# Decoder layer pair, stage 1: where VectorE scales the first head's probabilities, and where TensorE projects the second tile's values

## The chip, the cores and the metric

The kernel runs as one program on the 8 cores of one Trainium2 chip. Each core has TensorE (matrix products, PE in the rows; PEld is its weight load), VectorE (DVE), ScalarE (ACT), GpSimd (POOL) and SyncE (SP), which issues the transfers. The engines run side by side and wait for one another through semaphores. The time is device microseconds (us) of the slowest core. The cores exchange nothing; each computes its own rows.

## The reference, cut to what matters

Two decoder layers of three sublayers each, on x of shape 4 x 256 x 256. Only the first sublayer is touched:

```python
q = einsum('bpd,hde->bphe', x, W_Q) + b_Q        # 16 heads of 128
k = einsum('bpd,hde->bphe', x, W_K) + b_K
v = einsum('bpd,hde->bphe', x, W_V) + b_V
scores = einsum('bqhe,bkhe->bhqk', q, k) / sqrt(128)
attn = softmax(where(causal, scores, IGNORE), axis=-1)
z = einsum('bkhe,bhqk->bqhe', v, attn)
out = einsum('bqhe,hed->bqd', z, W_O) + b_O
x = layernorm(x + out)
# then cross attention, a second causal attention, and the second layer with its experts
```

## The kernel before, in words

Each core holds 256 tokens as two tiles of 128 rows: the first half of a sequence, which serves as keys, and the half that the core owns. Six stages run one after the other, one for each sublayer; stage 1, `self_attention`, is the one that changes. Every engine has a program of its own, in which the order of the instructions is written out by hand; an engine takes its instructions strictly in that order.

Stage 1 loops over 16 heads `h`. On TensorE, one round of the loop at L446 issues the scores of head `h` (`scores`, L399 for the first tile and L400 for the second), then queries and keys of head `h + 1` (`project`: L371 for heads 0 and 1, L375 from head 2), then for some heads the values of one tile for four heads (`values(g, t)`: L389 for the first four heads, L384 later), the output product of head `h - 3` (`project_out`, L431), the weighted values of head `h - 2` (`weigh`, L420 and L421) and the transposes of the probabilities of head `h - 1` (`turn_probs`, L409).

ScalarE takes queries and keys of a head out of PSUM (`keep_qk`, L478 and L480), which the next `scores` waits for through `qk_ready`. It also computes the exponentials (`exps`, L493), takes out the first tile's values (L487) and the turned probabilities (L500). VectorE adds the mask and finds the row maxima (`maxima`, L530), scales the probabilities by the reciprocal row sums (`normalise`, L536 and L539), takes out the second tile's values (`keep_v`, L523) and adds the bias to z (`keep_z`, L547 and L550).

Heads 0 and 1 are projected in plain fp32 from weights as loaded. From head 2 on, each weight chunk is split into two rounded parts: VectorE rounds it (`splits.vector`, the cast at L167), then GpSimd subtracts the rounded part from the original (`splits.gpsimd`, L172) and signals `lo_ready`. `project(2)` waits for the first of these subtractions. Chunks 0, 1 and 2 of the splits are the query and key weights of heads 2 and 3, those of heads 4 and 5, and the output weights of heads 0 to 3.

Weights arrive in a ring of eight slots of 512 KB, filled by SyncE in a fixed order (L116); a slot is loaded again when what it held has been read. The chunk of value weights of the first four heads is released by the second call of `values`, that of the first split by the first subtraction.

Of the kernel before, what the change touches and what calls it, by code (L numbers as in the profile page):

```python
# [25 lines left out]
TILES = 2  # L26
OWN = 1
TOK = TILES * P
HEADS = 16
# [3 lines left out]
QUAD = BANK // HD  # L33
# [22 lines left out]
def tile_cols(t):  # L56
    return slice(t * P, (t + 1) * P)
# [245 lines left out]
def self_attention(st, sem, d):  # L303
# [52 lines left out]
    def tensor(pe):  # L356
        def project(h):
            s = h % 2
            if h < 2:
                pe.wait_ge(*ring.arrival("sa_first", h))  # L360
            elif s == 0:
                pe.wait_ge(*splits.arrival("sa_qk", h // 2))
            if h >= 2:

                pe.wait_ge(qk_ready, h - 1)
            for r in range(2):
                dst = proj[s][:, r * TOK:(r + 1) * TOK]
                if h < 2:
                    w = ring.weights("sa_first", h, 2, DC, HD)
                    for c in range(DC):  # L370
                        last = pe.matmul(dst, w[:, r, c, :], st.xT[:, c, :], start=c == 0, stop=c == DC - 1)  # L371
                    continue
                w = splits.parts("sa_qk", h // 2, 2, 2, DC, HD)
                for c, k, m, first, end in passes():
                    last = pe.matmul(dst, w[:, k, s, r, c, :], xs[:, m, c, :], start=first, stop=end)  # L375
            last.then_inc(projected, 1)

        def values(g, t):
            pe.wait_ge(*(splits if g else ring).arrival("sa_wv", g))
            if g:  # L380
                pe.wait_ge((v0_ready, v1_ready)[t], g)
                w = splits.parts("sa_wv", g, DC, BANK)
                for c, k, m, first, end in passes():
                    last = pe.matmul(vbank[t][:, :], xs[:, k, c, tile_cols(t)], w[:, m, c, :], start=first,  # L384
                                     stop=end)
            else:
                w = ring.weights("sa_wv", 0, DC, BANK)
                for c in range(DC):
                    last = pe.matmul(vbank[t][:, :], st.xT[:, c, tile_cols(t)], w[:, c, :], start=c == 0,  # L389
                                     stop=c == DC - 1)  # L390
            last.then_inc(v_projected, 1)

        def scores(h):
            s = h % 2
            pe.wait_ge(qk_ready, h + 1)
            if h:

                pe.wait_ge(max_ready, 2 * h)
            pe.matmul(score[:, rows[0]], qT[s][:, tile_cols(0)], kT[s][:, tile_cols(0)], start=True, stop=True)  # L399
            pe.matmul(score[:, rows[1]], qT[s][:, tile_cols(1)], kT[s][:, :], start=True,  # L400
                      stop=True).then_inc(scored, 1)

        def turn_probs(h):
            s = h % 2
            pe.wait_ge(probs_ready, h + 1)
            if h:
                pe.wait_ge(probsT_ready, h)
            for j in range(3):
                last = pe.transpose(turn[:, tile_cols(j)], probs[s][:, tile_cols(j)], st.ident[:])  # L409
            last.then_inc(turned, 1)  # L410
# [13 lines left out]
        def project_out(h):  # L424
            if h % QUAD == 0:
                pe.wait_ge(*splits.arrival("sa_wo", h // QUAD))
            w = splits.parts("sa_wo", h // QUAD, QUAD, DM)
            pe.wait_ge(z_ready, h + 1)
            for t in range(TILES):
                for k, m in PASSES:  # L430
                    last = pe.matmul(out[:, t * DM:(t + 1) * DM], zs[h % 2][:, k, tile_cols(t)], w[:, m, h % QUAD, :],  # L431
                                     start=h == 0 and t == 0 and (k, m) == PASSES[0],
                                     stop=h == HEADS - 1 and t == TILES - 1 and (k, m) == PASSES[-1])
                if h == HEADS - 1:
                    last.then_inc(n.out_ready, 1)
            if h < HEADS - 1:
                last.then_inc(out_done, 1)
# [8 lines left out]
        for h in range(HEADS + 3):  # L446
            if h < HEADS:
                scores(h)
            if h + 1 < HEADS:
                if h == 1:  # L450
                    pe.wait_ge(st.xs_lo, 1)
                project(h + 1)
            if h == HEADS - 1:
                st.project_context_keys(pe)
            if h == HEADS:
                st.project_context_values(pe)
            if h < HEADS and h % QUAD < TILES:
                values(h // QUAD, h % QUAD)
            if h == HEADS + 1:
                st.turn_context_values(pe)  # L460
            if h >= 3:
                project_out(h - 3)
            if 2 <= h < HEADS + 2:
                weigh(h - 2)
            if h == 1:
                pe.wait_ge(st.ident_loaded, 16)
            if 1 <= h <= HEADS:
                turn_probs(h - 1)
            if h == HEADS + 1:
                for g in range(2):  # L470
                    st.fold_context_values(pe, g)
# [46 lines left out]
    def vector(dve):  # L518
        def keep_v(g):
            dve.wait_ge(v_projected, 2 * g + 2)  # L520
            if g >= 2:
                dve.wait_ge(z_done, QUAD * (g - 1))
            dve.tensor_copy(v[g % 2][:, 1, :], vbank[1][:, :]).then_inc(v1_ready, 1)  # L523

        def maxima(h):
            dve.wait_ge(scored, h + 1)
            if h >= 2:
                dve.wait_ge(turned, h - 1)
            for t in range(TILES):
                dve.tensor_tensor_reduce(probs[h % 2][:, rows[t]], score[:, rows[t]], st.mask[:, rows[t]], -1.0,  # L530
                                         LARGEST, ALU.add, ALU.min, negmax[h % 2][:, t:t + 1]).then_inc(max_ready, 1)

        def normalise(h):
            s = h % 2
            dve.wait_ge(exp_ready, TILES * h + TILES)
            dve.reciprocal(rinv[s][:, :], rowsum[s][:, :]).then_inc(rinv_ready, 1)  # L536
            dve.wait_ge(rinv_ready, h + 1)
            for t in range(TILES):
                last = dve.tensor_scalar(probs[s][:, rows[t]], probs[s][:, rows[t]], rinv[s][:, t:t + 1], None,  # L539
                                         ALU.mult)  # L540
            last.then_inc(probs_ready, 1)

        def keep_z(h):
            dve.wait_ge(z_done, h + 1)
            if h >= 2:
                dve.wait_ge(out_done, h - 1)
            dve.tensor_scalar(zs[h % 2][:, 0, :], zbank[:, 0:TOK], bias[:, 2, h:h + 1], None,  # L547
                              ALU.add).then_inc(z_hi, 1)
            dve.wait_ge(z_hi, h + 1)
            dve.scalar_tensor_tensor(zs[h % 2][:, 1, :], zbank[:, 0:TOK], bias[:, 2, h:h + 1], zs[h % 2][:, 0, :],  # L550
                                     ALU.add, ALU.subtract).then_inc(z_ready, 1)

        dve.wait_ge(st.bias_loaded, 16)
        dve.tensor_scalar(bias[:, 0, :], bias[:, 0, :], ATT_SCALE, None, ALU.mult).then_inc(bq_ready, 1)
        dve.wait_ge(st.xs_hi, 1)
        dve.tensor_tensor(xs[:, 1, :, :], st.xT[:, :, :], xs[:, 0, :, :], ALU.subtract).then_inc(st.xs_lo, 1)
        for h in range(HEADS + 2):
            if h < HEADS:
                maxima(h)
                if h == 0:  # L560
                    splits.vector(dve, 0)
                normalise(h)
            if h in (5, 6):
                t = h - 5
                dve.wait_ge(st.x_loaded, 32)
                dve.tensor_tensor(st.x[:, t, :], st.x[:, t, :], bo[:, :], ALU.add)
            if h == 0:
                splits.vector(dve, 1)
            elif h < HEADS - 3:
                splits.vector(dve, h + 1)  # L570
            elif h > HEADS - 3 and h < HEADS + 1:
                splits.vector(dve, h)
            if h < HEADS and h % QUAD == 1:
                keep_v(h // QUAD)
            if h >= 2:
                keep_z(h - 2)
            if h == HEADS:
                st.square_context_keys(dve)
        st.normalise_context_keys(dve)
        n.vector(dve)  # L580

    def gpsimd(pool):
# [3 lines left out]
        n.gpsimd(pool)  # L586

    return Programs(tensor, scalar, vector, gpsimd), n


# [1596 lines left out]
```

## Time and profile before

| what | value |
|---|---|
| median of the three runs shown | 260.42 us (250.76 to 267.64) |
| the profiled execution | 251.4 us |
| its span on the slowest core, core 2 | 249.6 us |
| spans of the other cores | 246.3 to 248.1 us |
| TensorE busy | 227.6 us, 91% of the span |
| VectorE, ScalarE, GpSimd busy | 60%, 52%, 36% of the span |

The span runs from a core's first to its last instruction; the execution's time is that of the slowest core with what lies around the span. The share of a busy engine is a mean over six stages, so what a change in stage 1 is worth has to be read in the stretch of stage 1 where it acts, and on the core that ends last.

### The profile page before, as it was taken

The numbers are of one execution on the slowest core, as the hardware profiler recorded it, in microseconds if no ns is written. First come the engines' busy times: TensorE is split into PE (matmuls) and PEld (weight loads), VectorE is DVE, ScalarE is ACT, GpSimd is POOL, SyncE is SP. The second block draws the span as 40 slices with busy tenths as digits, with TensorE's granted clock in tenths as the row PEclk, the third lists the DMA queues.
The fourth block names the chain that finished last, engine by engine and source line by source line (L and its number), as shares of the span: only waits on it lengthen the run. The fifth ranks groups of instructions, "written<-read, shape, count | busy, mean of one in ns | idle before, by whom it ended". The sixth has DMA issues, their size and how long they took to land.

```text
span 249.6 us, 4151 instructions; the slowest of 8 cores (246.3 to 249.6 us)
## 1 busy us (share of the span) xinstructions
PE 227.6 (91%) x1386; PEld 179.5 (72%) x1386; DVE 150.5 (60%) x457; ACT 130.6 (52%) x414; POOL 90.6 (36%) x62
## 2 busy tenths in 40 slices
PE   5799999999999999899868999799979898899992
PEld 1577999999997666788644865458647666699991
DVE  0186767657657685657955586449968575633122
ACT  3146644646645344888562477433271697685230
POOL 1065735655523721732403000019305000399900
PEclk9689999999999999999999999999999999999999
DMA  6998899652520420096002500059759259920000
GB/s 102 326 302 297 175 295 313 146 156 84 162 95 1 164 88 1 3 300 249 1 1 61 194 0 0 3 204 275 261 186 324 120 186 299 347 120 3 0 0 21
DMA packets 10677, 36.59 MB, mean 147 GB/s; under 512 B 2080, under 2 KB 2976, under 8 KB 9504
## 3 DMA queue, kind: packets, MB, share of 16 engines
q1 hardware_dynamic: 10656, 36.33, 45.8%
q8 instruction: 11, 0.18, 0.3%
q14 instruction: 10, 0.08, 0.1%
HBM read 36.19 MB, written 0.13 MB: 146 GB/s over the span
## 4 chain that ended last, share of the span: by engine, by line
PE 62%; issue 12%; POOL 9%; DVE 8%; ACT 5%; DMA 2%; POOLq 0%; SPq 0%; ACTq 0%; DVEq 0%
PE bank L375 8%; POOL rounded L1808 8%; PE banks4to L431 5%; PE bank L719 4%; PE bank L384 3%; PE banks4to L400 3%; PE banks4to L1441 3%; PE banks4to L420 3%; PE bank L371 2%; PE banks4to L1269 2%; PE banks4to L735 2%; DMA ring<-in_sa_qk 2%; PE banks4to L1457 2%; PE banks4to L409 2%; PE banks4to L399 2%
## 5 line engine op out<-in xcount | busy, mean ns | idle before, releaser
L172 POOL TENSOR_TENSOR rounded<-ring,rounded 128x1024 fp32r<-128x1024 f32 x18 | 42.8, 2379 | 45.3 <-DVE rounded L167 45.3
L278 POOL TENSOR_TENSOR rstd<-vareps,minus_half 128x1 f32<-128x1 f32 x8 | 4.6, 577 | 69.8 <-DVE vareps L258 43.4
L375 PE MATMUL bank<-xs,rounded 128*128 128x256 f32 x168 | 25.0, 298 | 0.0
L375 PEld LDWEIGHTS bank<-xs,rounded 128*128 128x128 f32 x168 | 22.1, 191 | 0.7
L493 ACT ACTIVATE area_a<-area_a 128x128 f32<-128x128 f32 (+1 forms) x32 | 14.3, 449 | 10.1 <-DVE area_a L530 10.1
L500 ACT ACTIVATE area_a<-banks4to 128x384 f32<-128x384 f32 x16 | 7.9, 491 | 20.2 <-PE banks4to L409 20.1
L1940 DVE SCALAR_TENSOR_TENSOR area_c<-banks4to,area_c 128x96 f32<-128x96 f32 x32 | 8.0, 312 | 16.7 <-ACT area_c L1897 16.7
L1808 POOL TENSOR_TENSOR rounded<-area_a,rounded 128x768 fp32r<-128x768 f32 x10 | 18.0, 1841 | 0.0
L922 POOL TENSOR_TENSOR area_b<-area_b,minus_half 128x4 f32<-128x4 f32 x8 | 8.1, 1009 | 19.5 <-DVE area_b L870 19.3
L431 PEld LDWEIGHTS banks4to<-rounded 128*128 128x128 f32 x96 | 12.9, 190 | 3.0 <-DVE rounded L550 0.9
L431 PE MATMUL banks4to<-rounded 128*128 128x256 f32 x96 | 14.5, 287 | 0.4 <-DVE rounded L550 0.4
L719 PE MATMUL bank<-rounded,xs 128*128 128x512 f32 x48 | 12.8, 406 | 0.4 <-issue 0.4
L530 DVE CUSTOM_DVE_ANT_0 area_a<-banks4to,masks 128x128 f32<-128x128 f32 (+1 forms) x32 | 10.2, 355 | 4.9 <-PE banks4to L400 4.8
L547 DVE TENSOR_SCALAR rounded<-banks4to,sa_bias 128x256 fp32r<-128x256 f32 x16 | 7.7, 483 | 8.8 <-PE banks4to L421 8.5
L167 DVE CAST rounded<-ring 128x1024 fp32r<-128x1024 f32 x18 | 13.0, 722 | 0.0
L478 ACT ACTIVATE area_a<-bank,sa_bias 128x256 f32<-128x256 f32 x16 | 7.6, 474 | 8.0 <-PE bank L371 6.7
L809 ACT ACTIVATE area_b<-area_b 128x64 f32<-128x64 f32 x32 | 10.7, 342 | 1.3 <-DVE area_b L883 1.3
L539 DVE TENSOR_SCALAR area_a<-area_a 128x128 f32<-128x128 f32 (+1 forms) x32 | 10.8, 378 | 0.6
L1858 PE MATMUL bank<-rounded,xs 128*128 128x384 f32 x48 | 10.8, 360 | 0.1
L400 PE MATMUL banks4to<-area_a 128*128 128x256 f32 x32 | 10.0, 396 | 0.0
L719 PEld LDWEIGHTS bank<-rounded,xs 128*128 128x128 f32 x48 | 8.5, 188 | 2.1 <-issue 0.6
L735 PEld LDWEIGHTS banks4to<-area_a,area_b 128*128 128x128 f32 x64 | 8.2, 191 | 2.4 <-ACT area_b L800 1.8
(262 smaller groups left out, 576.2 us busy)
## 6 DMA issues: line engine op xcount, KB each, us to landing
area_a<-in_ex_w SPq DMA_DIRECT2D x5, 1152.0 KB, 14.7
ring<-in_fa_wqo SPq DMA_DIRECT2D x8, 512.0 KB, 7.3
ring<-in_sa_qk SPq DMA_DIRECT2D x7, 512.0 KB, 10.6
area_b<-in_ex_w SPq DMA_DIRECT2D x3, 1152.0 KB, 10.2
ring<-in_sa_wv SPq DMA_DIRECT2D x4, 512.0 KB, 8.8
ring<-in_sa_wo SPq DMA_DIRECT2D x4, 512.0 KB, 9.9
ring<-in_ca_wq SPq DMA_DIRECT2D x4, 512.0 KB, 3.8
ring<-in_ca_wo SPq DMA_DIRECT2D x4, 512.0 KB, 3.2
```

What stands on the lines that cost most here:

```text
L167: dve.tensor_copy(self.slots[s][:, 0, :], self.ring.weights(name, index, SLOT)).then_inc(self.hi_ready, 1)
L172: pool.tensor_tensor(self.slots[s][:, 1, :], self.ring.weights(name, index, SLOT), self.slots[s][:, 0, :], ALU.subtract).then_inc(self.lo_ ...
L375: last = pe.matmul(dst, w[:, k, s, r, c, :], xs[:, m, c, :], start=first, stop=end)
L400: pe.matmul(score[:, rows[1]], qT[s][:, tile_cols(1)], kT[s][:, :], start=True, stop=True).then_inc(scored, 1)
L431: last = pe.matmul(out[:, t * DM:(t + 1) * DM], zs[h % 2][:, k, tile_cols(t)], w[:, m, h % QUAD, :], start=h == 0 and t == 0 and (k, m) == ...
L493: act.activation(probs[s][:, rows[t]], probs[s][:, rows[t]], ACT.Exp, bias=negmax[s][:, t:t + 1], scale=-1.0, accum_out=rowsum[s][:, t:t + ...
L539: last = dve.tensor_scalar(probs[s][:, rows[t]], probs[s][:, rows[t]], rinv[s][:, t:t + 1], None, ALU.mult)
L719: last = pe.matmul(qbank[t][:, :], xs[:, k, c, tile_cols(t)], w[:, m, c, :], start=first, stop=end)
L735: last = pe.matmul(scorebank[:, tile_cols(j)], qT[i % 2][:, j, :], kT[:, i // TILES, :], start=True, stop=True)
L809: last = act.activation(probs[s][:, j, :], cells[s][:, j, :], ACT.Exp, bias=negmax[s][:, j:j + 1], accum_out=rowsum[s][:, j:j + 1])
L1808: engine.tensor_tensor(self.part(i, 1), self.raw(i), self.part(i, 0), ALU.subtract).then_inc(self.arrival(i)[0], 1)
L1858: last = pe.matmul(bank[g % 2][:, 0:WIDTH], xs[:, k, c, :], w[m][:, c, :], start=first, stop=end)
```

## The change

Two orders change; no instruction is added or removed. On TensorE, the values of the second tile for the first four heads, `values(0, 1)`, are issued in round 1 ahead of `project(2)` instead of behind it. On VectorE, `normalise(0)` is issued ahead of the first cast of the splits instead of behind it.

```diff
         for h in range(HEADS + 3):
             if h < HEADS:
                 scores(h)
+            if h == 1:
+                values(0, 1)
+                pe.wait_ge(st.xs_lo, 1)
             if h + 1 < HEADS:
-                if h == 1:
-                    pe.wait_ge(st.xs_lo, 1)
                 project(h + 1)
             if h == HEADS - 1:
                 st.project_context_keys(pe)
             if h == HEADS:
                 st.project_context_values(pe)
-            if h < HEADS and h % QUAD < TILES:
+            if h < HEADS and h % QUAD < TILES and h != 1:
                 values(h // QUAD, h % QUAD)
...
         for h in range(HEADS + 2):
             if h < HEADS:
                 maxima(h)
+                normalise(h)
                 if h == 0:
                     splits.vector(dve, 0)
-                normalise(h)
```

## Rows read from the trace of the kernel before

**Rows 1.** The page, busy time of each engine.

```profile
PE 227.6 (91%) x1386; PEld 179.5 (72%) x1386; DVE 150.5 (60%) x457; ACT 130.6 (52%) x414; POOL 90.6 (36%) x62
```

**Rows 2.** Spans and mean granted clock of three of the eight cores.

```profile
core 0: 248.0 us, clock 1.000
...
core 2: 249.6 us, clock 0.986
...
core 5: 247.0 us, clock 1.000
```

**Rows 3.** Timeline, `scores(2)` on cores 0, 2 and 5: start, us, engine, line.

```profile
19.33 0.39 PE L399 MATMUL banks4to<-area_a 128*128 128x128 f32 x2
...
21.03 0.39 PE L399 MATMUL banks4to<-area_a 128*128 128x128 f32 x2
...
18.39 0.39 PE L399 MATMUL banks4to<-area_a 128*128 128x128 f32 x2
```

**Rows 4.** Chain of work that ended last, core 2, rounds 1 to 3: start, us.

```profile
17.73 1.42 PE bank L375 x12
19.15 1.72 PE bank L389 x4
20.87 0.33 PE banks4to L409 x3
21.20 0.22 PE banks4to L399 x2
21.42 0.43 PE banks4to L400 x2
21.85 1.43 PE bank L375 x12
...
24.27 0.44 PE banks4to L399 x2
24.71 0.43 PE banks4to L400 x2
```

**Rows 5.** Timeline, core 2, round 2's `keep_qk(3)` and the weight load behind it.

```profile
23.33 0.47 ACT L478 ACTIVATE area_a<-bank,sa_bias 128x256 f32<-128x256 f32 x1
...
23.70 0.47 ACT L480 ACTIVATE area_a<-bank,sa_bias 128x256 f32<-128x256 f32 x1
...
24.22 0.30 PEld L399 LDWEIGHTS banks4to<-area_a 128*128 128x128 f32 x2 [0.18 <-ACT area_a L480]
```

**Rows 6.** Timeline, core 2, VectorE and GpSimd around the first cast, and later scaling.

```profile
13.03 0.69 DVE L167 CAST rounded<-ring 128x1024 fp32r<-128x1024 f32 x1
...
13.79 2.35 POOL L172 TENSOR_TENSOR rounded<-ring,rounded 128x1024 fp32r<-128x1024 f32 x1 [12.42 <-DVE rounded L167]
...
14.02 2.47 DVE L539 TENSOR_SCALAR area_a<-area_a 128x128 f32<-128x128 f32 x2
...
16.41 0.68 DVE L167 CAST rounded<-ring 128x1024 fp32r<-128x1024 f32 x1
...
23.45 0.55 DVE L539 TENSOR_SCALAR area_a<-area_a 128x128 f32<-128x128 f32 x2
```

**Rows 7.** Timeline, core 5: `project(2)`, and the subtraction that it waits for.

```profile
14.84 1.67 PE L375 MATMUL bank<-xs,rounded 128*128 128x256 f32 x12 [1.82 <-issue]
...
12.40 2.34 POOL L172 TENSOR_TENSOR rounded<-ring,rounded 128x1024 fp32r<-128x1024 f32 x1 [11.03 <-DVE rounded L167]
```

**Rows 8.** Busy time by stretch, core 2: stretch, us, PE, PEld, DVE, ACT, POOL, PEclk, DMA.

```profile
5.00:6.00 1.00, 0.00 (x0) 0.00 (x0) 0.00 (x0) 0.00 (x0) 0.00 (x0) 1.00 0.70 98
...
7.00:8.00 1.00, 1.00 (x5) 0.90 (x6) 0.16 (x2) 0.00 (x0) 0.00 (x0) 0.95 0.97 371
8.00:9.00 1.00, 1.00 (x4) 0.82 (x3) 0.61 (x2) 0.00 (x0) 0.00 (x0) 0.50 0.98 365
...
14.00:15.00 1.00, 1.00 (x5) 0.81 (x4) 0.98 (x1) 0.00 (x0) 1.00 (x1) 0.63 0.96 254
```

## Prediction

> **What bounds the kernel now.** I read the page first: TensorE is busy for 91% of the span [rows 1], so TensorE's order of work sets the pace, and an edit on VectorE counts only where TensorE waits for it. The view of the cores comes next, because the time is that of the slowest core: core 2 ends last, with 249.6 us against 248.0 on core 0 and 247.0 on core 5 [rows 2]. Then I read the timeline of each core at the stretch that the change touches, and looked for a point from which all cores do the same. It is `scores(2)`, the first work behind both edits. It starts at 21.03 us on core 2, at 19.33 on core 0 and at 18.39 on core 5 [rows 3]. Span less that start is 228.57, 228.67 and 228.61 us. So what follows `scores(2)` is one rigid chain of about 228.6 us, whatever came before, and the question shrinks to one: when does `scores(2)` begin, on the core where it begins last?
>
> On core 2 the chain of waits is unbroken TensorE work there: `project(2)` at 17.73 us, the second tile's values at 19.15, the transposes of head 0 at 20.87, `scores(2)` at 21.20 and 21.42 [rows 4]. `project(2)` waits for nothing on this core. On core 5, whose first weights landed earlier, it does: TensorE idles 1.82 us, until the first subtraction of GpSimd, begun at 12.40 and 2.34 long, is over at 14.74, and starts `project(2)` at 14.84 [rows 7]. The same kernel thus has two kinds of cores, early ones that wait for the split and late ones that do not, and a late one ends last.
>
> **The change part by part: VectorE.** Before, the first cast starts at 13.03, GpSimd's subtraction at 13.79, and the scaling that stands behind the cast runs from 14.02 to 16.49, 2.47 us for what later takes 0.55 [rows 6]. It runs beside the subtraction, whose end at 16.14 is what it outlasts. Put ahead, it should cost 0.55: 14.02 to 14.57. The cast then starts near 14.5 in place of 13.03, since it no longer runs in the shadow of the exponentials; the subtraction follows 0.76 us behind the cast's start, as 13.79 follows 13.03, and ends near 15.3 + 2.35 = 17.6 instead of 16.14. The second cast can start near 15.1 rather than 16.41. On core 2 the split is 1.5 us later and the scaling 1.9 us earlier.
>
> Neither is on the path. The scaling is read by the transposes at 20.87 [rows 4], 4.4 us after it ends even now. The subtraction is read by `project(2)`, which after the other edit starts at 19.45, 1.8 us after 17.6. If the second cast goes ahead of the first subtraction and makes it wait until the cast ends, the subtraction is at worst one cast, 0.7 us, later [rows 6], and 1.1 us of cover is left. I cost this edit at nothing on core 2; without that cover each microsecond of lateness would be one of the end. The second subtraction follows the first on GpSimd, so it ends near 17.6 + 2.4 = 20.0 at the latest, and is wanted by `project(4)` in round 3, after the L400 of 24.71 [rows 4].
>
> The Trainium skill (SBUF — State Buffer, "Who interferes with whom") says that VectorE in a two-port mode and GpSimd share a port pair that the first to start keeps for its whole instruction while the other blocks. The row of 2.47 us against 0.55 agrees. By that rule the second cast, ready just before the subtraction, would hold it up for the rest of a cast; by the rows alone it may or may not.
>
> **TensorE.** Four products of the values, 1.72 us, go ahead of 1.42 us of `project(2)` [rows 4]. The sum of the work stays. What goes is cover: `scores(2)` needs queries and keys of head 2, which ScalarE takes out of PSUM only after `project(2)` ends. Before, 1.72 + 0.33 us of other TensorE work lay between; after, only the transposes, 0.33.
>
> The price of the uncovered step is in the rows of the next round, where the cover is also thin. `project(3)` ends at 21.85 + 1.43 = 23.28. ScalarE starts at 23.33 (0.05 later), takes until 23.70 + 0.47 = 24.17 (0.84), the weight load of the next scores starts at 24.22 (0.05) [rows 5], and L400, the second tile's scores, stands at 24.71 (0.49, for L399 with its load laid bare) [rows 4]. Together 0.05 + 0.84 + 0.05 + 0.49 = 1.43 us from the end of a projection to L400. Without that wait it is the transposes and L399, 0.33 + 0.22 = 0.55.
>
> On core 2: `scores(1)` ends at 17.73 as before; values until 19.45; `project(2)` until 20.87; L400 at 20.87 + 1.43 = 22.30, against 21.42 now. That is **0.88 us later**. ScalarE is free by then: it has finished `exps(1)`, and `keep_qk(2)` is next in its order. Behind the wait stand, on TensorE, everything of round 2; on VectorE `maxima(2)`; both belong to the rigid chain.
>
> The bounds: if the weight load hides under the transposes, the loss is 0.05 + 0.84 + 0.05 - 0.33 = 0.61; if then the 0.22 us that L399 already loses in round 3 (0.44 against 0.22 [rows 4]) also goes, because `keep_v` of VectorE comes earlier, 0.4. Above, if another such 0.22 is added, 1.1. I take 0.88, since the row that gives it is the same wait one round on.
>
> **Transfers.** No issue is added. The slot of the first value weights is released 1.4 us earlier, so its next load and those queued behind it on SyncE start up to that much earlier; the slot of the first split is released 1.5 us later, but its load is queued behind and not yet due. I take zero.
>
> **The sum.** 249.6 + 0.88 = 250.5 us of span on core 2, and with the 1.8 us that lie around the span in the profiled execution (251.4 - 249.6), 251.4 + 0.88 = **252.3 us**. That execution is 9 us under the median of the three runs shown, 260.42; the runs lie 17 us apart with one and the same program, and no step here acts on that spread.
>
> **Rivals.** *Faster: the core that ends last is one that waits.* With an idle time w ahead of `project(2)`, the change costs 0.88 - w as long as w is under 1.72. Above 0.88 it gains; on core 5, where w is 1.82, `project(2)` cannot start before 14.84, and from there L400 comes after 1.42 + 1.43 = 2.85 instead of 21.42 - 17.73 = 3.69 us: a gain of 0.84, or about 0.3 if the second cast holds up the subtraction. That gives 250.6 us if such a core is the slowest. Against it: the waiting core 5 ends 2.6 us before core 2, and a late start is both what makes a core last and what takes its wait away. Chance 0.14.
>
> *Nothing: something later takes it up.* For it: round 3 has 0.22 us of wait. Against it: the constant 228.6 us on three cores whose starts differ by 2.6 us. It gives 251.4. Chance 0.08.
>
> *Slower: TensorE's clock falls in the new gap.* Core 2's clock was at its upper level while TensorE stood idle (the stretch from 5 to 6 us has none of its work), and went to 0.50, the lower of its two levels, late in the stretch from 7 to 8; it came back within the stretch from 14 to 15 [rows 8]. By the mean clocks, 0.95 and 0.63, that is from about 7.9 to 14.7, 6.8 us at half speed, at most 3.4 us of work lost. If the gap ahead of `scores(2)`, 0.6 to 0.9 us, brought the same, the time would be 251.4 + 0.9 + 3.4 = 255.7, slower by 1.7%; beyond 2% only if the lower level lasted over 8 us. Against it: core 5 idled 1.82 us in one piece [rows 7] and kept a mean clock of 1.000 [rows 2]. The Trainium skill (TensorE: Matmul & The Clock Gate, "The HAM clock gate") says that the array's clock is set by how busy it recently was, which speaks for this rival. Chance 0.08.
>
> **How the numbers follow.** The forecast has the remaining 0.70, and its own range is 251.8 to 252.5 (0.4 to 1.1 on 251.4). The whole range takes in the gain on the fastest run shown, 250.76 - 0.84 = 249.9, and the loss on the median, 260.42 + 1.1 = 261.5. A measurement of this kernel can tell about 2%, 5 us, from no change; every case but the extreme of the clock's lies within that. Faster 0.03, same 0.92, slower 0.05.
>
> **What would show it.** Right: on the slowest core the values (L389) stand directly behind `scores(1)`, `project(2)` directly behind them, and TensorE idles about 0.9 us before L400 of `scores(2)`, released by ScalarE's L480; the first scaling takes near 0.55 us; span less start of `scores(2)` stays near 228.6. Wrong: an idle time ahead of `project(2)` on the slowest core, a first subtraction that ends after 19.4 on core 2's time, `scores(2)` that starts without waiting for ScalarE, or a lower granted clock behind the gap.

## The result, and the profile after

| | before | after |
|---|---|---|
| median of the comparison on record | 264.03 us (6 runs, 250.76 to 280.66) | 274.48 us (6 runs, 268.25 to 281.03) |
| ratio | | 1.0738, 95% interval 1.0621 to 1.0855 |
| profiled execution | 251.4 us | 268.25 us |

The prediction was 252.3 us with a range of 249.9 to 261.5: the result lies outside, far on the slow side. In every one of the eight executions listed for the changed kernel at least one pair of cores has a mean granted clock of about 0.89 or 0.83. The ratio is worked out from fast runs alone, and it sets 269.8 and 270.08 us of the changed kernel, each with a pair near 0.89 on both dies, against 250.76 and 252.01 us of the kernel before. The two medians differ by 4%, because four of the six executions of the kernel before took 260 to 281 us as well; the clocks of these four are not on record. In three further comparisons, below, the same two kernels differ by 0.3 to 0.5%.

The page of the profile after, of its slowest core, core 1: TensorE's busy time, against [rows 1], and its granted clock in 40 slices of the span.

```profile
PE 246.6 (93%) x1386; PEld 194.8 (73%) x1386; DVE 150.4 (56%) x457; ACT 130.6 (49%) x414; POOL 90.3 (34%) x62
...
PEclk9988888888888888888888888899999999999999
```

Spans and mean clocks of five cores, against [rows 2]:

```profile
core 0: 265.3 us, clock 0.887
core 1: 266.5 us, clock 0.887
core 2: 251.7 us, clock 1.000
core 3: 247.0 us, clock 1.000
core 4: 249.0 us, clock 0.999
```

Core 1 by stretches (stretch, us, then the busy time of PE, PEld, DVE, ACT and POOL, the clock, DMA), as [rows 8] for core 2 before:

```profile
15.00:16.00 1.00, 1.00 (x4) 0.38 (x2) 1.00 (x1) 0.00 (x0) 0.95 (x1) 1.00 0.91 310
16.00:17.00 1.00, 1.00 (x7) 0.75 (x6) 1.00 (x5) 0.26 (x1) 0.42 (x1) 0.86 1.01 389
17.00:18.00 1.00, 1.00 (x10) 1.00 (x9) 0.26 (x4) 0.73 (x4) 1.00 (x1) 0.81 1.05 365
174.00:176.00 2.00, 1.65 (x10) 1.28 (x10) 0.96 (x5) 1.50 (x5) 0.00 (x0) 0.81 0.00 0
176.00:178.00 2.00, 1.44 (x34) 0.75 (x32) 0.28 (x1) 0.38 (x1) 0.00 (x0) 0.98 0.04 8
```

Cores 0 and 1 are 14 to 15 us longer than core 2, and waits don't hold these: TensorE's idle time is 266.5 - 246.6 = 19.9 us of the span, where it was 249.6 - 227.6 = 22.0 before. The clock does: 0.81 from between 16 and 17 us until about 176 us. TensorE did the same 1386 products in 246.6 us instead of 227.6. On core 1 `scores(2)` starts at 19.14 us and the span ends 247.36 us later, where [rows 2, 3] have 228.6: 18.8 us more, behind both edits. That is where the time of this profiled execution went.

Core 2 of the same execution ran at the full clock by its record and shows what the edits do. TensorE, and ScalarE's `keep_qk(2)`, against [rows 4, 5] (start, us; the lines of the changed kernel are one higher from `scalar` on):

```profile
18.78 1.88 PE L389 MATMUL bank<-ring,xT 128*128 128x512 f32 x4
20.09 1.99 PE L375 MATMUL bank<-xs,rounded 128*128 128x256 f32 x12
21.92 0.49 PE L409 MATMUL banks4to<-ident,area_a 128*128 128x128 f32 x3
23.01 0.49 PE L399 MATMUL banks4to<-area_a 128*128 128x128 f32 x2 [0.60 <-ACT area_a L481]
23.33 0.60 PE L400 MATMUL banks4to<-area_a 128*128 128x256 f32 x2
...
22.12 0.47 ACT L479 ACTIVATE area_a<-bank,sa_bias 128x256 f32<-128x256 f32 x1 [1.82 <-PE bank L375]
...
22.49 0.47 ACT L481 ACTIVATE area_a<-bank,sa_bias 128x256 f32<-128x256 f32 x1
```

VectorE and GpSimd there, against [rows 6]:

```profile
14.81 0.55 DVE L540 TENSOR_SCALAR area_a<-area_a 128x128 f32<-128x128 f32 x2
15.27 1.29 DVE L167 CAST rounded<-ring 128x1024 fp32r<-128x1024 f32 x2
16.04 5.04 POOL L172 TENSOR_TENSOR rounded<-ring,rounded 128x1024 fp32r<-128x1024 f32 x2 [14.67 <-DVE rounded L167]
```

`project(2)` ends at 20.09 + 1.99 = 22.08; ScalarE starts 0.04 later, takes 0.84, and TensorE follows 0.05 later, after 0.60 us of idling behind L481. The scaling takes 0.55 us instead of 2.47. The span ends 251.7 - 23.01 = 228.69 us after the start of `scores(2)`. The steps worked out for TensorE and ScalarE are in these rows.

### The profile page after: what moved, and what is told of

Same layout as the page of the kernel before. It is cut to its first block, busy times and chain, and to the rows that moved or that the text cites. A ratio compares the mean times of both kernels' runs of the same rounds, so it can differ in the third digit from the quotient of the medians.

```text
span 266.5 us, 4151 instructions; the slowest of 8 cores (246.6 to 266.5 us)
## 1 busy us (share of the span) xinstructions
PE 246.6 (93%) x1386; PEld 194.8 (73%) x1386; DVE 150.4 (56%) x457; ACT 130.6 (49%) x414; POOL 90.3 (34%) x62
## 4 chain that ended last, share of the span: by engine, by line
PE 68%; issue 10%; POOL 8%; DVE 6%; ACT 4%; DMA 2%; POOLq 0%; SPq 0%; ACTq 0%; DVEq 0%
PE bank L375 8%; POOL rounded L1809 7%; PE banks4to L431 5%; PE bank L720 4%; PE bank L384 4%; PE banks4to L420 3%; PE banks4to L400 3%; PE banks4to L736 3%; PE banks4to L1442 3%; PE banks4to L1270 2%; PE banks4to L1024 2%; DMA ring<-in_sa_qk 2%; PE banks4to L409 2%; PE banks4to L1458 2%; PE banks4to L399 2%
## 5 line engine op out<-in xcount | busy, mean ns | idle before, releaser
L375 PE MATMUL bank<-xs,rounded 128*128 128x256 f32 x168 | 28.2, 325 | 0.0
L375 PEld LDWEIGHTS bank<-xs,rounded 128*128 128x128 f32 x168 | 25.0, 222 | 1.6 <-issue 0.5
L431 PEld LDWEIGHTS banks4to<-rounded 128*128 128x128 f32 x96 | 14.6, 219 | 3.4 <-issue 2.5
L431 PE MATMUL banks4to<-rounded 128*128 128x256 f32 x96 | 16.0, 309 | 0.3 <-DVE rounded L551 0.3
L720 PE MATMUL bank<-rounded,xs 128*128 128x512 f32 x48 | 14.5, 448 | 0.7 <-issue 0.7
L167 DVE CAST rounded<-ring 128x1024 fp32r<-128x1024 f32 x18 | 13.8, 764 | 0.9 <-DMA ring<-in_sa_qk 0.9
L720 PEld LDWEIGHTS bank<-rounded,xs 128*128 128x128 f32 x48 | 9.9, 220 | 2.5 <-issue 1.0
L736 PEld LDWEIGHTS banks4to<-area_a,area_b 128*128 128x128 f32 x64 | 9.7, 222 | 2.4 <-ACT area_b L801 1.9
L736 PE MATMUL banks4to<-area_a,area_b 128*128 128x128 f32 x64 | 10.1, 311 | 1.4 <-ACT area_b L801 1.4
L420 PE MATMUL banks4to<-area_a 128*128 128x256 f32 x32 | 11.2, 436 | 0.0
L400 PE MATMUL banks4to<-area_a 128*128 128x256 f32 x32 | 11.0, 431 | 0.0
```

The lines of the kernel that those rows point to most:

```text
L167: dve.tensor_copy(self.slots[s][:, 0, :], self.ring.weights(name, index, SLOT)).then_inc(self.hi_ready, 1)
L420: pe.matmul(zbank[:, 0:TOK], v[g % 2][:, 0, head], probsT[s][:, 0:TOK], start=True, stop=False)
L720: last = pe.matmul(qbank[t][:, :], xs[:, k, c, tile_cols(t)], w[:, m, c, :], start=first, stop=end)
L736: last = pe.matmul(scorebank[:, tile_cols(j)], qT[i % 2][:, j, :], kT[:, i // TILES, :], start=True, stop=True)
```

## The experiments

Two questions. Is the lower clock of a pair a consequence of the change (call this the theory of density: the change fills TensorE's idle time ahead of `project(2)` on early cores, and so packs its work tighter in the first 20 us), or does it strike either kernel (the theory of chance)? And what do the edits cost where the clock is full: the uncovered wait for ScalarE (the wait theory), or something else?

**The kernel before, again.** No edit.

> The kernel before, once more, as a measure of what chance alone does to a comparison. Theory of chance (the lower clock of a pair of cores, 0.81 from about 16 to 176 us, strikes any build of this program alike): some executions near 251 us and some at 267 to 281, and a ratio that may differ from 1 by several per cent in either direction. Theory of density (the change packs TensorE tighter in the first 20 us and so brings the lower clock on more often): ratio 1.00 within 1%, and a good part of the executions, near half, without any pair of cores at 0.89 mean clock.

Ratio 0.9981 (0.9948 to 1.0014). In this comparison 5 of the 35 executions of the kernel before had a core under 0.95, and 3 of the control's 12.

**Both edits, again.** The change as it stands.

> The changed kernel again, beside the control. Theory of chance: about as many executions with a pair of cores at 0.89 as the control has. Theory of density: nearly every execution has one (it was so in all of the first eight), and the ratio stays at 1.06 to 1.08. Both: on cores at a mean clock of 1.00 the spans lie at 246 to 252 us, the slowest of them about 0.9 us over those of the control, with 0.6 us of TensorE idling behind ScalarE's L481 ahead of scores(2).

Ratio 1.0046 (1.0012 to 1.0079), about 1.2 us; 3 of 13 executions had a pair at the lower clock. The first eight executions do not repeat: 10 of 13 are without it, and the 7% is gone.

**TensorE's edit alone.**

```diff
             if h < HEADS:
                 scores(h)
+            if h == 1:
+                values(0, 1)
+                pe.wait_ge(st.xs_lo, 1)
             if h + 1 < HEADS:
-                if h == 1:
-                    pe.wait_ge(st.xs_lo, 1)
                 project(h + 1)
...
-            if h < HEADS and h % QUAD < TILES:
+            if h < HEADS and h % QUAD < TILES and h != 1:
```

> Only TensorE's order is changed: the second tile's values ahead of project(2). The wait theory: the same 0.88 us ahead of scores(2) on late cores, VectorE's first scaling still 2.47 us; span less start of scores(2) 228.6. Density: lower clock as often as with both edits, since the idle time ahead of project(2) is what is filled. Chance: as often as in the control.

Ratio 1.0025 (0.9984 to 1.0067); none of 12 executions at the lower clock, although this edit is what fills the idle time. That speaks against density. The first scaling still took 2.46 us, on core 5.

**VectorE's edit alone.**

```diff
                 maxima(h)
+                normalise(h)
                 if h == 0:
                     splits.vector(dve, 0)
-                normalise(h)
```

> Only VectorE's order is changed: the first scaling ahead of the first cast. The wait theory: scaling 0.55 us, first subtraction ends 1.5 us later; on late cores project(2) now waits about 0 to 0.5 us, on early cores as long as before; spans of cores at full clock within 0.5 us of the control. Density: the lower clock is about as rare as in the control. Chance: as often as in the others.

Ratio 1.0066 (1.0028 to 1.0104), the highest of the three, though their intervals overlap, and the expectation for late cores (0 to 0.5 us of waiting) missed. Core 0 of its trace, TensorE's `project(2)`, VectorE's first two casts, GpSimd's first two subtractions, VectorE's second scaling, and the subtractions' shortest, median and longest duration in ns:

```profile
17.63 1.67 PE L375 MATMUL bank<-xs,rounded 128*128 128x256 f32 x12 [1.55 <-issue]
...
14.03 1.29 DVE L167 CAST rounded<-ring 128x1024 fp32r<-128x1024 f32 x2
14.80 5.07 POOL L172 TENSOR_TENSOR rounded<-ring,rounded 128x1024 fp32r<-128x1024 f32 x2 [13.42 <-DVE rounded L167]
...
17.66 2.55 DVE L539 TENSOR_SCALAR area_a<-area_a 128x128 f32<-128x128 f32 x2
...
L172 POOL TENSOR_TENSOR rounded<-ring,rounded x3: 2381/2386/2726, 14.8 to 20.9; 128x1024 fp32r<-128x1024 f32 x3
```

`project(2)` idles 1.55 us, until the first subtraction is over at 14.80 + 2.73 = 17.53. That one lasts 2.73 us instead of 2.35: the second cast, ready just ahead of it and running until 14.03 + 1.29 = 15.32, is the likely reason. And VectorE does not keep what it won: both subtractions now stand back to back, and the stall that the first scaling lost comes back at the second, which takes 2.55 us where it took 1.33 on core 0 before.

**The wait, measured core by core.** Cores differ in when their first weights land and in how long `project(0)` takes, so one number compares kernels: from the start of the first product to L400 of `scores(2)`, less the duration of `project(0)`. It is read on late cores at full clock whose `project(1)` took 1.89 us; late cores whose `project(1)` took longer follow below the table. These are the rows (first product, then L400; where an edit adds a line above it L400 is L401), of the kernel before on core 0, TensorE's edit alone on core 5, VectorE's alone on core 0, and both on core 4.

The kernel before, core 0:

```profile
6.33 3.62 PE L371 MATMUL bank<-xT,ring 128*128 128x256 f32 x8 [0.99 <-DMA ring<-in_sa_qk]
...
19.56 0.60 PE L400 MATMUL banks4to<-area_a 128*128 128x256 f32 x2
```

TensorE's edit alone, core 5:

```profile
6.36 3.68 PE L371 MATMUL bank<-xT,ring 128*128 128x256 f32 x8 [1.02 <-DMA ring<-in_sa_qk]
...
20.52 0.60 PE L400 MATMUL banks4to<-area_a 128*128 128x256 f32 x2
```

VectorE's edit alone, core 0:

```profile
6.33 3.67 PE L371 MATMUL bank<-xT,ring 128*128 128x256 f32 x8 [0.99 <-DMA ring<-in_sa_qk]
...
21.40 0.60 PE L400 MATMUL banks4to<-area_a 128*128 128x256 f32 x2
```

Both edits, core 4:

```profile
6.19 3.66 PE L371 MATMUL bank<-xT,ring 128*128 128x256 f32 x8 [0.85 <-DMA ring<-in_sa_qk]
...
17.48 1.67 PE L375 MATMUL bank<-xs,rounded 128*128 128x256 f32 x12
...
20.41 0.60 PE L400 MATMUL banks4to<-area_a 128*128 128x256 f32 x2
```

| kernel | working | us | against before |
|---|---|---|---|
| before | 19.56 - 6.33 - 3.62 | 9.61 | |
| TensorE's edit | 20.52 - 6.36 - 3.68 | 10.48 | +0.87 |
| VectorE's edit | 21.40 - 6.33 - 3.67 | 11.40 | +1.79 |
| both | 20.41 - 6.19 - 3.66 | 10.56 | +0.95 |
| values halved | 19.90 - 6.82 - 3.46 | 9.62 | +0.01 |
| values halved, and VectorE's edit | 20.70 - 6.57 - 3.57 | 10.56 | +0.95 |
| both, two idle products in the gap | 20.66 - 6.45 - 3.65 | 10.56 | +0.95 |
| both, six idle products | 21.13 - 6.40 - 3.75 | 10.98 | +1.37 |

TensorE's edit costs 0.87 where 0.88 was worked out. In the chain of waits it is 0.60 us of idling and 0.27 us of L399 with its weight load laid bare, 0.49 us on core 5 against 0.22 on core 0 before. The two edits don't add up: the values that TensorE puts ahead of `project(2)` cover the subtraction that VectorE made late.

The core that the prediction was worked out on, core 2 before, is a late core of another kind: its `project(1)` took 3.14 us. Core 3 of the first trace of both edits is its like, with 3.15 us. First core 2 of the kernel before, then core 3:

```profile
6.92 2.80 PE L371 MATMUL bank<-xT,ring 128*128 128x256 f32 x8 [1.94 <-DMA ring<-in_sa_qk]
21.26 0.60 PE L400 MATMUL banks4to<-area_a 128*128 128x256 f32 x2
...
6.82 2.79 PE L371 MATMUL bank<-xT,ring 128*128 128x256 f32 x8 [1.88 <-DMA ring<-in_sa_qk]
18.77 2.00 PE L375 MATMUL bank<-xs,rounded 128*128 128x256 f32 x12
22.03 0.60 PE L400 MATMUL banks4to<-area_a 128*128 128x256 f32 x2
```

By the same working that is 21.26 - 6.92 - 2.80 = 11.54 us and 22.03 - 6.82 - 2.79 = 12.42, so both edits together cost 0.88 us there, and `project(2)` waits for nothing.

**The gap filled.** Both edits, and idle products between the transposes and `scores(2)`, two of them or six.

```diff
             if 1 <= h <= HEADS:
                 turn_probs(h - 1)
+            if h == 1:
+                keep_busy(pe, st, zbank, 2)
```

> Both edits, and two idle products of the identity (0.43 us) on a bank that is not in use yet, between the first head's transposes and scores(2). If TensorE's gap is a wait for ScalarE, they are free: from the first product to L400 of scores(2) late cores take as long as with both edits, 14.2 us, and the gap shrinks from 0.60 us to about 0.2. If the gap were TensorE's own cost, 0.43 us more.

> The same with six idle products (1.28 us), more than the wait holds. Wait theory: no idle time ahead of scores(2), and L400 about 0.4 us later than with both edits (0.33 + 1.28 + 0.22 = 1.83 us behind project(2) instead of 1.43). Otherwise 1.28 us later.

With two, core 4:

```profile
6.45 3.65 PE L371 MATMUL bank<-xT,ring 128*128 128x256 f32 x8 [1.10 <-DMA ring<-in_sa_qk]
...
19.57 0.59 PE L208 MATMUL banks4to<-masks 128*128 128x512 bf16 x2
20.33 0.49 PE L399 MATMUL banks4to<-area_a 128*128 128x128 f32 x2 [0.17 <-ACT area_a L483]
20.66 0.60 PE L400 MATMUL banks4to<-area_a 128*128 128x256 f32 x2
```

With six, core 0:

```profile
6.40 3.75 PE L371 MATMUL bank<-xT,ring 128*128 128x256 f32 x8 [1.06 <-DMA ring<-in_sa_qk]
...
20.91 0.39 PE L399 MATMUL banks4to<-area_a 128*128 128x128 f32 x2
21.13 0.60 PE L400 MATMUL banks4to<-area_a 128*128 128x256 f32 x2
```

Two idle products are free and shrink the gap from 0.60 to 0.17 us; six take it away and cost 0.42 (expected about 0.4). The gap is a wait for ScalarE, and the wait theory's size of it holds.

**The values halved around `project(2)`**, VectorE as before.

```diff
-        def values(g, t):
+        def values(g, t, part=range(DC)):
...
-                for c in range(DC):
+                for c in part:
...
-            last.then_inc(v_projected, 1)
+            if DC - 1 in part:
+                last.then_inc(v_projected, 1)
...
+            if h == 1:
+                values(0, 1, [0])
+                pe.wait_ge(st.xs_lo, 1)
             if h + 1 < HEADS:
-                if h == 1:
-                    pe.wait_ge(st.xs_lo, 1)
                 project(h + 1)
+            if h == 1:
+                values(0, 1, [1])
...
-            if h < HEADS and h % QUAD < TILES:
+            if h < HEADS and h % QUAD < TILES and h != 1:
```

> TensorE: half of the second tile's values (0.86 us) ahead of project(2), half behind it; VectorE's order as before the change. The wait theory: late cores lose nothing against the kernel before, because 0.86 + 0.33 us now cover ScalarE's 0.94 us, and the subtraction is as early as before; from the first product to scores(2) they take 13.0 us, as before, against 13.9 with both edits. Early cores gain up to 0.86 us, part of it given back one round on. Since a late core ends last: 0.995 to 1.001 of the time before, below the 1.0046 of both edits. The rival, that it is not the uncovered step that costs but the values standing ahead of project(2) as such: about half of the 0.88 us on late cores.

> TensorE: half of the second tile's values ahead of project(2), half behind it, VectorE's order as before; again, for its ratio. The single traces so far say that late cores take as long as before (from the first product to scores(2), less the length of project(0), 9.38 us, as before the change) and that early cores are up to 0.7 us faster and give part of that back. Wait theory: ratio 0.994 to 1.002 against the kernel before, and 0.3 to 0.6% under the changed kernel. If the values ahead of project(2) cost by themselves: 1.002 or more.

Core 4 of its first trace:

```profile
6.82 3.46 PE L371 MATMUL bank<-xT,ring 128*128 128x256 f32 x8 [1.49 <-DMA ring<-in_sa_qk]
...
19.90 0.60 PE L401 MATMUL banks4to<-area_a 128*128 128x256 f32 x2
```

Late cores lose nothing (+0.01), which decides against the rival that the values cost by standing ahead. The first comparison gave no ratio: 6 of its 8 executions had a pair at the lower clock. The second gave 1.0013 (0.9969 to 1.0057): no gain over the kernel before that could be told from none. Its distance to the changed kernel, 0.2% beside it where 0.3 to 0.6% was expected, is inside both intervals too. That it does not beat the kernel before fits a late core that ends last and has nothing to win; it is argued and not shown.

**The same with VectorE's edit.**

> The halves of the values on either side of project(2), and VectorE's scaling ahead of the first cast. The wait theory: the subtraction now ends about 1.9 us later than in the kernel before on late cores, as with VectorE's edit alone, where project(2) idled 1.55 us; half of the values, 0.86 us, covers part of it, so project(2) idles 0.6 to 0.8 us on late cores and scores(2) is that much late. If VectorE's edit costs by something else than the late subtraction, the idle time ahead of project(2) isn't shortened by 0.86 us.

Core 7, the one late core of this trace whose `project(0)` took as long as in the table:

```profile
6.57 3.57 PE L371 MATMUL bank<-xT,ring 128*128 128x256 f32 x8 [1.24 <-DMA ring<-in_sa_qk]
...
17.77 1.67 PE L375 MATMUL bank<-xs,rounded 128*128 128x256 f32 x12 [0.69 <-issue]
...
20.70 0.60 PE L401 MATMUL banks4to<-area_a 128*128 128x256 f32 x2
```

TensorE idles 0.69 us ahead of `project(2)`, which is 1.55 - 0.86: half of the values covers as much as it lasts. VectorE's edit costs by the late subtraction. That `scores(2)` is late by no more than this idle time did not come true: it is 0.94 us late, 0.25 more than the idle time, as 1.79 is 0.24 more than 1.55.

**Both edits twice more, for the clock.**

> The changed kernel once more, for the size of its loss and for how often a pair of cores runs at a mean clock near 0.89. Wait theory: ratio 1.001 to 1.008. Theory of chance for the clock: the share of such executions like that of the kernel before in the same comparison. Theory of density: most of them here, few there.

> The changed kernel beside it. Wait theory: ratio 1.002 to 1.008 against the kernel before. For the lower clock of a pair of cores, chance: as often as in the kernel before in this comparison.

Ratios 1.0028 (0.9970 to 1.0086) and 1.0035 (1.0006 to 1.0063). How many executions had a core under 0.95:

| comparison | kernel before | both edits | other kernels |
|---|---|---|---|
| first | 5 of 35, control 3 of 12 | 3 of 13 | 0 of 12, 2 of 12 |
| second, same chip, later | 11 of 17 | 8 of 14 | 6 of 8, 2 of 3, 3 of 3 |
| third, another chip | 4 of 23 | 0 of 12 | 2 of 12, 0 of 1 |
| all | 23 of 87 | 11 of 39 | |

The share differs between occasions, on one chip from about a sixth to two thirds, and not between kernels: 26% against 28%. In the second comparison both kernels had pairs of cores with spans near 258, 266 and 277 us, at mean clocks of about 0.93, 0.89 and 0.83. Chance it is, as far as these three comparisons go. That the comparison on record fell on such an occasion, and met the changed kernel eight times of eight, is the likely reading, and the kernel before, with four of six executions of 260 us and more, fits it; but that occasion can't be had again, so for it this is argued and not shown.

## Why the prediction was wrong, and what in it held

**Bounds: held in part.** One rigid chain follows `scores(2)`: 228.69 us after it on core 2, with nothing of the first 20 us in it. It is rigid only at a full clock: with the pair at 0.81 it was 247.36. And the core where it begins last does not always end last. In the trace of the control core 5 ended last, with 249.2 us, though its `scores(2)` began at 18.96 and that of core 0 at 19.96. Its chain took 230.24 us, that of core 0 228.64, and its clock fell late (stretch, us, busy times, then the clock as the last figure but two):

```profile
210.00:215.00 5.00, 4.09 (x17) 3.02 (x18) 3.56 (x15) 2.58 (x5) 0.55 (x1) 0.82 1.01 310
215.00:220.00 5.00, 5.00 (x27) 4.97 (x26) 1.87 (x8) 3.52 (x7) 4.96 (x3) 0.84 0.72 298
```

On core 0 the clock is 1.00 in both stretches. The same is seen on core 0 of the first trace of both edits (0.97 and 0.68, 230.29 us), which ended last there. These 1.6 us come to a core of either kernel and are nearly twice the 0.88 that was worked out.

**TensorE's edit: held.** 0.05 + 0.84 + 0.05 of ScalarE's step showed as 0.04 + 0.84 + 0.05, and the loss on late cores as 0.87 where 0.88 was taken. The idle time was 0.60 us and not the 0.9 that were named as a sign: the transposes, 0.33, lie inside ScalarE's step, as the lower bound's 0.61 had it.

**VectorE's edit, "I cost this edit at nothing on core 2": held for such a core, a small miss on other late ones.** The 1.8 us of cover were worked out on core 2, whose `project(1)` ran at half clock before [rows 8] and so gave the subtraction time that other late cores don't have. On a core of its kind, core 3 above, both edits cost 0.88 us, nothing more than TensorE's alone. On core 4 of the trace with both edits the first subtraction, begun at 14.65 and 2.73 long, ends at 17.38 and `project(2)` starts at 17.48: the cover is used up, and the edit costs 0.95 - 0.87 = 0.08 us. Without the values ahead it costs 1.79. That the second cast would go ahead was left open between the rows and the rule; it does, and the subtraction takes 2.73 us. The Trainium skill (SBUF — State Buffer, "Who interferes with whom") gives the shared pair to the instruction that starts first, and these rows agree in that the subtraction is the longer one, by some 0.35 us of the 0.52 us that the cast still ran on core 0 with VectorE's edit alone (15.32 - 14.80).

**The sum: held where the clock did.** 0.88 us is 0.35% of 251.4; three comparisons give 0.46, 0.28 and 0.35%, each with an interval of 0.3 to 0.6% to either side. That the middles come so near is partly luck: they bear out the direction and the rough size, and the traces the 0.88.

**The step that failed: the spread of the runs put at nothing, because "no step here acts on that spread", and the upper end of 261.5 built on it.** The sentence itself fits the three later comparisons; what does not follow from it is that the spread stays out of the time. The three runs shown lay 17 us apart, I took their median as the far end of the range, and gave 0.92 to a change within 2%. In the executions whose clocks are listed such a spread is the lower clock of a pair of cores, which adds 18.8 us when it lasts until 176 us, and 258.38 - 228.6 = 29.8 us when it lasts to the end, as on core 0 of the second trace of both edits (277.1 us, mean clock 0.827). Six runs on each side can catch it unequally, and no case of the prediction stood for that: a pair at 0.81 in the executions after and not in those before that they are compared with, 251.4 + 0.9 + 18.8 = 271 us. The three runs shown, two of them 260 and 268 us, were the hint. What brings the lower clock on stays open.

**The rivals.** *The clock falls in the new gap* is not what happened: on core 1 the clock fell between 16 and 17 us, ahead of the gap, which ends at 19.14, to 0.81 and not to 0.50, and it falls as often in the kernel before, which has no such gap. *A core that waits ends last* did not come about in the profiles of both edits. Of the kernel before it did once: core 5 of the control, where TensorE idles 0.74 us ahead of `project(2)`, ended last, by the late fall of its clock; with that idle time the rival's 0.88 - w is 0.14 us. *Something later takes it up* did not happen on late cores: 228.69 us lie behind the start of `scores(2)` on core 2 of the profile after, and 228.70 on core 3 of the first trace of both edits. What early cores gain is partly given back in round 3, as on core 3 of the changed kernel's first profile, whose `scores(3)` waits for ScalarE again:

```profile
21.61 0.49 PE L399 MATMUL banks4to<-area_a 128*128 128x128 f32 x2 [0.52 <-ACT area_a L481]
```

## What to carry to other kernels

Work that stands between a producer and its consumer is cover on one side and delay on the other: moved ahead of one wait it uncovers the next, so both waits have to be priced, on the core that ends last. A cover read on one core holds for cores of its kind; read it on several, above all where one of them ran at another clock. And where a few runs of one program lie several per cent apart, the granted clock of every core comes before any ratio, and a case for it belongs in the range.

## What the runs showed of the hardware that was not expected

A pair of neighbouring cores (0 and 1, or 2 and 3, and so on) runs at a granted clock of 0.81 for 160 us or to the end, in an execution in which other cores stay near 1.00. The Trainium skill (TensorE: Matmul & The Clock Gate, "Seeing it yourself") tells of a peak-current limiter that takes a whole die to 13/16. The level agrees, 13/16 being 0.81. The extent differs in the profile after, where cores 2 and 3 of the same die stayed at 1.000, and there the measurement decides. In the third comparison, on another chip, it agrees: in all six executions with a core at the lower clock, four of the kernel before and two of the values halved, all four cores of a die had it (0.875 to 0.886 on cores 0 to 3 of one, and 0.99 on the others). What sets it off and what releases it these runs don't show.

The first projection takes up to twice as long on late cores, 3.62 to 3.75 us on many of them, with a granted clock of 1.00 in the records. The kernel before, core 0, first its products, then the stretch they lie in (the clock is the last figure but two):

```profile
6.33 3.62 PE L371 MATMUL bank<-xT,ring 128*128 128x256 f32 x8 [0.99 <-DMA ring<-in_sa_qk]
...
8.00:9.00 1.00, 1.00 (x3) 0.75 (x3) 0.28 (x1) 0.00 (x0) 0.00 (x0) 1.00 0.87 297
```

On early cores the same eight products take 1.89 us, and on core 2 before eight such products took 3.14 us where the record has 0.50 until late in the stretch from 14 to 15 [rows 8]. Whether the clock was lower on core 0 than its record these runs don't show; but in the first 10 us the duration of a known product is to be read beside the recorded clock.
